# Reordering the first two batches of a selective-scan block: statistics, a projection's waits, and batch 0's second exponentials

**Profile.** One profiled execution on the slowest core, in us unless ns is written; L12 is line 12 of the kernel. 1 busy time (PEld: TensorE's weight loads), 2 busy tenths in 40 slices (PEclk: granted clock), 3 DMA queues, 4 the chain that ended last, 5 costly groups with the idle time before them and its releaser, 6 DMA issues.

```text
span 1428.9 us, 16076 instructions
## 1 busy us (share of the span) xinstructions
PE 1236.8 (87%) x5453; PEld 632.4 (44%) x5453; DVE 807.6 (57%) x1193; ACT 714.6 (50%) x977; POOL 430.5 (30%) x451
## 2 busy tenths in 40 slices
PE   1875648899989999999999998999999988987997
PEld 0342423455445454555345454545345544552442
DVE  5854666456565756655564756665574543564233
ACT  3353525544674375645673376536564465425334
POOL 0052625302712074203712082205511162106200
PEclk9976768999999999999999999999999998997998
DMA  6216334110743038200842056202821073201102
GB/s 241 79 40 222 112 117 119 46 43 16 263 115 89 1 136 256 59 29 24 281 108 67 0 179 212 78 10 87 275 71 48 12 249 84 78 30 59 30 1 87
DMA packets 83168, 144.81 MB, mean 101 GB/s; under 512 B 25504, under 2 KB 58288, under 8 KB 80944
## 3 DMA queue, kind: packets, MB, share of 16 engines
q1 hardware_dynamic: 69392, 109.46, 24.3%
q0 software_dynamic: 12288, 34.68, 7.4%
q10 hardware_dynamic: 1440, 0.05, 0.1%
HBM read 92.19 MB, written 51.98 MB: 101 GB/s over the span
## 4 chain that ended last, share of the span: by engine, by line
PE 42%; issue 17%; POOL 13%; DVE 11%; ACT 9%; DMA 7%; SPq 1%; ACTq 0%; DVEq 0%; POOLq 0%
PE c_ps L807 12%; POOL rows L1690 7%; PE c_ps L631 6%; PE c_ps L633 6%; PE c_ps L632 6%; DMA x<-in_x 4%; POOL yg L1631 3%; POOL gate_p L1688 2%; PE b_ps L778 2%; PE b_ps L779 2%; PE a_ps L631 1%; DMA rows<-rows_sb,idx_a 1%; ACT decay L999 1%; PE a_ps L632 1%; PE a_ps L633 1%
## 5 line engine op out<-in xcount | busy, mean ns | idle before, releaser
L807 PE MATMUL c_ps<-u_xs,out_w 128*128 128x512 f32 x512 | 229.6, 601 | 4.2 <-ACT gr L1039 3.7
L631 PE MATMUL c_ps<-xn,in_w 128*128 128x512 f16 x448 | 171.1, 382 | 14.0 <-ACT gr L1039 11.4
L632 PE MATMUL c_ps<-xn,in_w 128*128 128x512 f16 x448 | 170.8, 381 | 0.0
L633 PE MATMUL c_ps<-xn,in_w 128*128 128x512 f16 x448 | 170.8, 381 | 0.0
L1690 POOL DMA_INDIRECT rows<-rows_sb,idx_a x128 | 151.8, 1186 | 33.5 <-issue 28.8
L1631 POOL DMA_INDIRECT yg<-y_rows,idx_c x128 | 148.9, 1163 | 37.8 <-issue 37.1
L807 PEld LDWEIGHTS c_ps<-u_xs,out_w 128*128 128x128 f32 x512 | 97.2, 192 | 120.2 <-issue 105.3
L1058 ACT ACTIVATE gr<-c_ps,out_b 128x512 f32<-128x512 f32 x64 | 44.0, 687 | 202.1 <-PE c_ps L807 202.1
L631 PE MATMUL a_ps<-decay,in_w 128*128 128x512 f16 x256 | 104.3, 407 | 32.0 <-ACT u_xs L977 16.8
L1610 POOL TENSOR_TENSOR rs<-gv,cst 128x4 f32<-128x4 f32 (+1 forms) x11 | 15.0, 1361 | 375.7 <-DVE gv L1292 375.7
L1661 POOL TENSOR_TENSOR w_own<-w_end,cst 128x256 f32<-128x256 f32 x16 | 9.9, 621 | 351.5 <-DVE w_end L1439 351.5
(11 more groups left out here) (215 smaller groups left out, 2372.7 us busy)
## 6 DMA issues: line engine op xcount, KB each, us to landing
xp<-rows SPq DMA_DIRECT2D x16, 1092.0 KB, 7.4
xa<-in_x SPq DMA_DIRECT2D x8, 2048.0 KB, 9.8
y_rows<-xp SPq DMA_DIRECT2D x16, 1024.0 KB, 4.6
x<-in_x SPq DMA_DIRECT2D x28, 512.0 KB, 5.1
rows_sb<-c_rows SPq DMA_DIRECT2D x56, 256.0 KB, 4.7
out<-x SPq DMA_DIRECT2D x28, 512.0 KB, 3.0
xn<-in_in_w SPq DMA_DIRECT2D x1, 2048.0 KB, 7.7
rows<-rows_sb,idx_a POOLq DMA_INDIRECT x128
```

The source lines that it names most:

```text
L631: nc.tensor.matmul(out, w[:, 0, kt, cols], hi[kt], start=kt == 0, stop=False)
L632: nc.tensor.matmul(out, w[:, 0, kt, cols], lo[kt], start=False, stop=False)
L633: mm = nc.tensor.matmul(out, w[:, 1, kt, cols], hi[kt], start=False, stop=kt == KT - 1)
L807: mm = nc.tensor.matmul(c_ps[c_bank(c, use)][:, :], out_w[:, kt, m * P:(m + 1) * P], u[:, kt, :], start=kt == 0, stop=kt == KT - 1)
```

**Timings so far.**

| what | before |
|---|---|
| median of 3 runs | 1431.34 us (1429.6 to 1432.34) |
| profiled execution, its own time | 1430.74 us |
| its span | 1428.9 us |
| TensorE busy | 1236.8 us (87%) |
| VectorE busy | 807.6 us (57%) |
| ScalarE busy | 714.6 us (50%) |
| GpSimd busy | 430.5 us (30%) |

**Computes.**

```python
xz = silu(in_proj_w @ gn(x) + in_proj_b)             # 1536 x 1024 per image
x_ssm, res, gate = split(xz, 3)
xf = silu(depthwise_conv3(x_ssm))
dt, B_t, C_t = split(dbc_w @ xf + dbc_b)             # per head: 1, 8, 8 rows
dt = softplus(dt)
perm = argsort(mobius score of each token)           # per head; the scan order
y = selective_scan(xf[perm], dt[perm], A, B_t[perm], C_t[perm], D)[inverse perm]
x = x + silu(out_proj_w @ (y * silu(gate) + res) + out_proj_b)
x = x + weight @ gn(x) + bias
```

**Change tried.** Three edits. VectorE's prologue does the first batch's statistics and their aggregation before the coefficients' norms, and the mean steps before the weights' maximum. TensorE's dt/B/C projection waits for each tile of `xf` just before it is read, and no longer for all four at once. For batch 0, the filling work of slot 7 stands ahead of that slot's read-out on every engine, and on ScalarE head 1's exponentials (`scan_step(b, 1, 0)`) follow it there; they are left out at their old place in the second half.

```diff
                             if shift and slot in (1, 2):
                                 late(b, slot - 1)
+                            if isinstance(b, int) and b == 0 and n == 0 and slot == 2 * KT - 1:
+                                fill(n, slot)
+                                if exps_early:
+                                    scan_step(b, 1, 0)
                             early = exps_early and not shifted(b)
                             if early and n == 0 and slot == LAST_SLOT:
                                 scan_step(b, 1, 0)
-                            if slot - shift in STEP_AT and not (early and n == 1 and STEP_AT[slot] == 0):
+                            if slot - shift in STEP_AT and not (exps_early and not last_batch(b)
+                                                               and not (isinstance(b, int) and b == 1) and n == 1 and STEP_AT[slot] == 0):
                                 scan_step(b, n, STEP_AT[slot - shift])
                             elif slot == (2 * KT - 1 if shift else LAST_SLOT) and (n == 0 or alone(b)):
                                 scan_step(b, n, LAST_STEP)
-                        if isinstance(b, int) and b == 0:
+                        if isinstance(b, int) and b == 0 and not (n == 0 and slot == 2 * KT - 1):
                             fill(n, slot)
...
             def project_dbc(a):
 
-                pe.wait_ge(s_xf, (a + 1) * KT)
                 if isinstance(a, int) and a == 0:
                     pe.wait_ge(s_wp, 2 * 16)
                 after(pe, *a_free(a, A_DBCT))
                 for kt in range(KT):
+                    pe.wait_ge(s_xf, a * KT + kt + 1)
                     for q in range(NN):
...
             def prologue():
-                mobius_norms()
                 for kt in range(KT):
                     norm_stats(0, kt)
                 norm_aggr(0, None)
+                mobius_norms()
+                norm_mean(0, None)
                 weight_abs(0)
                 weight_diag(0)
-                norm_mean(0, None)
                 weight_scale(0)
                 norm_var(0, None)
                 token_parts()
```

**Outcome.** The edit saved 0.57% of the run time.

| what | before | after |
|---|---|---|
| median | 1431.34 us (1429.6 to 1432.34, 3 runs) | 1422.41 us (1421.4 to 1423.65, 3 runs) |
| profiled execution, its own span | 1428.9 us | 1420.6 us |
| TensorE, VectorE, ScalarE, GpSimd busy | 1236.8, 807.6, 714.6, 430.5 us | 1235.8, 810.5, 715.3, 427.6 us |

The kernel is 8.93 us faster by the medians; the ratio is 0.9943, 95% interval 0.9924 to 0.9963, which is 8.2 us (5.3 to 10.9). Predicted were 1423.0 us, in 1420.3 to 1427.3. No engine does less work: the gain is idle time in the first 200 us. A second comparison gave more, 1431.01 to 1420.68 us (ratio 0.9922, interval 0.9908 to 0.9937).

The account below looks back on a forecast made before the run. In the first 200 us one chain, from a landed transfer through VectorE, ScalarE and GpSimd, was taken to bound the kernel. 4.5 + 0 + 4.0 = 8.5 us off 1431.3; predicted 1423.0 us, range 1420.3 to 1427.3.

Parts of the forecast that it names:

- The statistics could run in VectorE's idle time: VectorE's prologue: 4.84 us of statistics and aggregation, moved ahead, end near 14.3 us in idle time; about 4.5 us gained.
- The wait per tile is worth nothing: TensorE's dt/B/C projection: batch 1's ends some 4 us earlier, but softplus waits for batch 0's scattered rows; counted 0.
- The second head's exponentials, put ahead of the read-out, would gain 4.0 us: Batch 0, ScalarE: head 1's exponentials end before VectorE's skip additions at 166.5 us, removing 3.98 us idle; about 4.0 us.
- the transposes moved ahead of the read-out would hold TensorE: Rival, batch 0: TensorE held until their bank is free, start's gain lost, about 1434 us; no separate chance, slower 0.03.
- Everything behind the start shifts as a block: From ScalarE's split of the weights, at 25.46 us before, everything behind it starts about 4.5 us earlier.
- No later wait would give it back: After batch 2's normalised input at 200.5 us, nothing seen waits for a fixed time; both gains, 4.5 and 4.0 us, stay.

**Why the prediction was right.**

The forecast was 1423.0 us (its sum, 8.5 us off 1431.3, gives 1422.8), and 1422.41 us was measured, a gain of 8.93 us. The main cause is two moves on one chain. In each, an engine stood idle for a late event while work that needed nothing of that event stood behind it in program order. With the reordered start alone the kernel was 3.9 us faster (2.4 to 5.1), with the second head's exponentials alone 3.6 us (1.9 to 5.3). With both and without the wait per tile it was 6.6 us faster (4.6 to 8.6) on one chip, and on another it had the same median of 1420.68 us as the whole change. With the wait per tile alone it was unchanged (ratio 1.0000, 0.9988 to 1.0012). That the forecast came within 0.6 us is in part luck: the interval of the measured gain reaches from 5.3 to 10.9 us.

- *The statistics could run in VectorE's idle time, which would bring everything behind them 4.5 us earlier.* Right. They started at 8.81 us in place of 15.87 and ended before the coefficients landed. That took 5.2 us of statistics and aggregation out of the stretch behind the landing; the mean steps, 0.7 us, came into it, and the landing was 0.1 us later. ScalarE's weight split moved from 25.46 to 21.04 us, 4.42 us.
- *The wait per tile is worth nothing.* Right for the time within 1.7 us, but the reason given, that softplus still waits for the scattered rows, did not hold in every trace. In batch 0 TensorE waits for a token count before the projection in any case. In batch 1 the projection's copy came 7.8 us earlier, and softplus still waited for the rows. Without the edit, though, the table load behind the late copy is close to the rows' arrival. In the kernel before it ended 0.6 us ahead; with the exponentials alone it ended 1.2 us behind, with the reordered start alone 0.5 us behind, and with both 0.8 us behind in one trace and ahead in another. So the term was not 0 but 0 to 1.2 us from trace to trace, below what the times resolve.
- *The second head's exponentials, put ahead of the read-out, would gain 4.0 us.* Right in mechanism, and the size agrees within the interval. 3.6 us were timed, and from softplus to `w_end`, the first VectorE step that needs these exponentials, the chain was 3.7 us shorter. VectorE's 3.98 us of idle time are gone, and `w_end` now follows the last skip addition. The missing 0.3 us lie in the read-out ahead of it: the last skip addition started 38.90 us behind softplus before and 39.24 us after. The prediction feared that the transposes moved ahead of the read-out would hold TensorE; they cost it nothing, since it still idled 3.1 us after them for a mask product of VectorE (4.7 us before).
- *Everything behind the start shifts as a block.* Not in a single trace, but on average. In the two profiled executions of the first comparison the scattered rows came 5.75 us earlier, and batch 1's last convolved tile only 3.0 us (116.75 to 113.73 us). Over all eight traces, three with the old start and five with the new, the rows were read at 126.1 us on average and at 121.7 us, 4.4 us earlier, and the last convolution step began at 116.2 and 111.7 us, 4.5 us earlier. The section at the end takes up what moves the single traces.
- *No later wait would give it back.* Largely right: of 9.47 us at `w_end` 9.04 us were left at batch 2's normalisation and 8.3 us at the end of the profiled execution. In between VectorE waits 2.16 us in place of 1.67 for the second part of the next read-out. The range of 7 us was not too wide: by the medians the same kernel stood 8.9 us below its reference once and 10.3 us once.

**What to carry to other kernels.**

In a prologue, sort each engine's work by when its inputs land, and not by topic: find the instruction whose idle time ends on a late transfer, and ask what behind it needs only what is there already. The gain is the work that leaves the stretch behind the late event, less what comes into it, and not how much earlier the moved work starts (here it started 7.1 us earlier and the chain gained 4.4). A producer that ends much earlier is worth nothing while its consumer waits for another input; look how large that margin is, and at more than one trace: here it went from 0.6 us of room to 1.2 us of delay between kernels with the same start.

**What the runs showed of the hardware.**

TensorE's clock did not rise at the same place in the work. Batch 1's projection began after a lighter stretch at 1.2 GHz. Before, it began at 90.04 us and its matmuls fell from 0.43 to 0.22 us apart at 92.96 us, 2.9 us later; after, it began at 85.50 us and they did so at about 91.3 us, 5.8 us later. That is not the edit's doing: in another execution of the same changed kernel it began at 85.73 us and they did so at about 88.6 us, 2.9 us later, and with the exponentials alone, which changes nothing ahead of this point, 6.0 us passed (90.05 to about 96.0 us). Windows before and after, with the columns window, its length, busy time of TensorE, weight loads, VectorE, ScalarE and GpSimd, granted clock, DMA share and GB/s; first before:

```profile
86.00:92.00 6.00, 3.93 (x13) 2.30 (x14) 4.88 (x9) 4.46 (x7) 5.01 (x4) 0.50 0.06 23
92.00:98.00 6.00, 6.00 (x27) 2.63 (x26) 0.25 (x1) 1.56 (x2) 4.90 (x7) 0.92 0.32 117
```

and after:

```profile
86.00:92.00 6.00, 6.00 (x18) 2.19 (x17) 0.38 (x3) 0.78 (x1) 5.04 (x7) 0.57 0.25 90
92.00:98.00 6.00, 6.00 (x29) 2.72 (x28) 3.32 (x3) 1.56 (x2) 5.14 (x6) 1.00 0.22 78
```

A clock share of 0.50 is 1.2 GHz and 1.00 is 2.4 GHz. In the two profiled executions of the first comparison the start of this projection moved by 4.5 us and its convolutions by some 3; in the other execution of the changed kernel the last convolution moved by 4.4 us (115.43 to 111.08 us). The Trainium skill (TensorE: Matmul & The Clock Gate, section "What's actually happening") says that the clock's monitor runs freely and does not restart with the kernel. The 5.8 us and 2.9 us in two executions of one kernel agree with that.

The times of single executions go with the clock. In the six executions of the whole change in the second comparison the slowest, 1423.12 us, had a mean granted clock of 0.933 and the fastest, 1416.21 us, one of 0.944. A straight line fitted over the 93 executions whose clock is on record, with a mean for each group of executions of one kernel, gives 0.5 us less for each 0.001 of mean clock. In the second comparison the kernel before had 0.934 on average and the whole change 0.9375, which by this line is an estimated 1.7 us of its larger gain. This is a correlation; no run sets the clock, and whether an edit changes it is not shown.

The scatter of batch 0, by which GpSimd issues the indirect transfers that write the rows in scan order, has the same instructions in every kernel. From its first instruction to the end of its last issue it took 29.8 us before and 28.7 us after; in the six other traces it took 28.8 to 29.9 us, with no order by edit. VectorE read the rows 10.3 to 10.5 us after the end of the last issue in all eight traces, so a longer scatter delays softplus's input by as much. An issue takes 0.96 us where VectorE is idle, and up to 1.99 us elsewhere. A small instruction of GpSimd that stands ahead of each pair of issues, the gate (`gate_p`, 128x1), shows the same: 0.20 us as a rule, 1.22 us when it meets a convolution on VectorE. The timeline before:

```profile
103.82 1.28 DVE L1374 SCALAR_TENSOR_TENSOR xf<-u_xs,conv_w,xf 128x1024 f32<-128x1024 f32 x1
103.93 1.22 POOL L1688 TENSOR_TENSOR gate_p<-cst 128x1 f32<-128x1 f32 x1
...
105.14 1.28 DVE L1377 SCALAR_TENSOR_TENSOR xf<-u_xs,conv_w,xf 128x1024 f32<-128x1024 f32 x1
105.31 1.98 POOL L1690 DMA_INDIRECT rows<-rows_sb,idx_a  x1 [0.16 <-POOL gate_p L1688]
```

The gate ends at 105.15 us, 0.05 us after the convolution's 105.10 us. The Trainium skill (SBUF — State Buffer, section "Who interferes with whom") says that a VectorE instruction with two inputs in SBUF and a GpSimd instruction that reads SBUF exclude each other; the gate's 1.22 us agree. Of the 1.2 us between the two large steps of the first profile 1.1 us are the scatter's own length, by how it fell against VectorE's instructions. That is read from the traces and not isolated by a run.
